# The expert layer of an audio tower with tiles of 128 sorted rows in place of 256

### What does this kernel compute?

```python
def _L1_ffn_ref(x, Wg, bg, W1, b1, W2, b2):      # x is the layer norm of h
    xf = x.reshape(-1, d)                        # 8000 x 128
    scores = softmax(xf @ Wg + bg)               # 8 experts
    sc, idx = the largest score and its expert
    for e in range(8):                           # W1[e] 128 x 512, W2[e] 512 x 128
        h = relu(xf @ W1[e] + b1[e]) @ W2[e] + b2[e]
        out = where(idx == e, h, out)
    return out * sc
h = h + _L1_ffn_ref(_layernorm(h), ...)
```

### What was edited?

The constant TILE goes from 256 to 128. What follows from it: the number of tiles goes from 40 to 72, the slots from 10240 to 9216; a tile has one block of 128 rows instead of two (S is 1), so one transpose, one addition with scale and one scatter in place of two; its matmuls, copies out of PSUM and relus have 128 columns in place of 256. The second matmuls have 128 columns as before, half as many per tile. Four chunks, four relus, and one copy of the weights (128 x 1028 values) per tile stay as they are.

```diff
-TILE = 256
+TILE = 128
 NTILES = (N + E * (TILE - 1)) // TILE
 NTILES += -NTILES % 4
```

### What did one profiled run look like?

One profiled execution on the slowest core, in us unless ns is written; L12 is line 12 of the kernel. 1 busy time (PEld: TensorE's weight loads), 2 busy tenths in 40 slices (PEclk: granted clock), 3 DMA queues, 4 the chain that ended last, 5 costly groups with the idle time before them and its releaser, 6 DMA issues. The chain is left out here.

```text
span 1777.9 us, 29279 instructions
## 1 busy us (share of the span) xinstructions
PE 1151.2 (65%) x8325; PEld 744.4 (42%) x8325; DVE 909.7 (51%) x2249; ACT 538.6 (30%) x1310; POOL 920.9 (52%) x798
## 2 busy tenths in 40 slices
PE   5379999997611128576077788888775470048886
PEld 4346666664111116455023444444433370037775
DVE  5746666665867942111165666767572370014332
ACT  2246666664100213121022222222221140014443
POOL 4844333341300667777478767676760227734443
PEclk9789999998855559888578999999998655569998
DMA  2120000000600013433613333434343482322321
GB/s 70 34 93 1 1 0 0 0 0 24 167 6 4 2 58 68 63 51 48 100 18 53 72 55 69 68 59 76 50 76 55 116 258 75 81 81 81 87 83 32
DMA packets 172485, 103.79 MB, mean 58 GB/s; under 512 B 104262, under 2 KB 165074, under 8 KB 171281
## 3 DMA queue, kind: packets, MB, share of 16 engines
q1 hardware_dynamic: 148578, 81.67, 20.5%
q0 software_dynamic: 22016, 21.10, 6.2%
q10 hardware_dynamic: 1839, 0.36, 0.1%
HBM read 53.95 MB, written 50.21 MB: 59 GB/s over the span
## 5 line engine op out<-in xcount | busy, mean ns | idle before, releaser
L1823 POOL TENSOR_TENSOR oa_prod_pool<-oa_q,oa_k 128x1680 f32<-128x1680 f32 (+7 forms) x128 | 297.1, 2359 | 45.2 <-PE oa_p_sc L1897 36.6
L665 ACT ACTIVATE at_probs<-at_p_s,at_neg_top 125x125 f32<-125x125 f32 x512 | 145.8, 373 | 116.4 <-DVE at_neg_top L739 116.3
L739 DVE TENSOR_REDUCE at_neg_top<-at_p_s 125x4 f32<-125x500 f32 x128 | 86.7, 678 | 115.2 <-PE at_p_s L541 113.8
L1926 PE MATMUL oa_p_zk<-oa_dense,oa_v_ones 125*32 125x125 f32 x1024 | 91.9, 530 | 79.7 <-DMA oa_dense<-diagonals 79.7
L2660 POOL DMA_INDIRECT out_dram<-tp_result,tp_token x80 | 81.8, 1022 | 118.2 <-DVE tp_result L2753 106.0
L541 PE MATMUL at_p_s<-at_k_heads,at_q 128*125 128x500 f32 x256 | 133.8, 603 | 4.3 <-POOL at_k_heads L474 4.3
L2173 DVE TENSOR_TENSOR oa_prod_dve<-oa_p_q,oa_k 128x1728 f32<-128x1728 f32 (+1 forms) x64 | 126.7, 2001 | 7.5 <-ACT oa_k L2070 6.4
L1438 POOL DMA_INDIRECT h_rows<-ec_y,ec_rows_out x64 | 101.1, 1579 | 24.3 <-issue 22.9
L2721 ACT ACTIVATE tp_hidden<-tp_p_hidden,tp_now 128x256 f32<-128x256 f32 x160 | 70.9, 475 | 99.4 <-PE tp_p_hidden L2685 99.4
L550 PEld LDWEIGHTS at_p_st<-ident,at_probs 125*125 125x125 f32 x512 | 75.6, 188 | 59.0 <-issue 58.3
L2433 POOL DMA_INDIRECT slot_rows<-di_rows,di_slot x64 | 76.2, 1190 | 43.9 <-issue 43.9
(11 more groups left out here) (342 smaller groups left out, 2744.3 us busy)
## 6 DMA issues: line engine op xcount, KB each, us to landing
slot_rows<-di_empty SPq DMA_DIRECT2D x1, 10320.0 KB, 39.0
tp_rows<-slot_rows SPq DMA_DIRECT2D x40, 258.0 KB, 2.7
diagonals<-oa_probs SPq DMA_DIRECT2D x16, 515.6 KB
oa_dense<-diagonals SPq DMA_DIRECT2D x16, 500.0 KB
oa_dense<-diagonals SPq DMA_DIRECT2D x16, 372.0 KB
experts<-in_m_pack_dram SPq DMA_DIRECT2D x1, 4112.0 KB, 46.1
ec_w<-in_e_w_dram SPq DMA_DIRECT2D x16, 256.0 KB, 3.5
diagonals<-at_zeros SPq DMA_DIRECT2D x2, 1953.1 KB
```

Of the source, the lines that this page charges most:

```text
L665: last = act.activation(probs[half][:, j, :], p_s[half][0:L, j * L:(j + 1) * L], ACT.Exp, bias=neg_top[:, b, h:h + 1], scale=-1.0)
L739: dve.tensor_reduce(neg_top[:, b, half * HALF:(half + 1) * HALF], p_s[half][0:L, 0:HALF * L].rearrange("n (h m) -> n h m", h=HALF), AX_X, ...
L1823: last = pool.tensor_tensor(prod_pool[SLOT[u]][:, a:e, :, lo:L], query_window(q_sb[p], e - a, lo), key_window(p, e - a, first, lo), ALU.mult)
L1926: last = pe.matmul(p_zk[32 * q:32 * q + 32, 2 * j + half, :], v_ones[p][:, b, h, :], dense[p][:, :, b * NH + h], start=True, stop=True)
```

### How long did it take before?

| | |
|---|---|
| time, median of 3 | 1776.24 us (1775.77 to 1778.94) |
| profiled execution | 1779.63 us, span 1777.9 us |
| TensorE matmuls busy | 1151.2 us, 65% |
| VectorE busy | 909.7 us, 51% |
| GpSimd busy | 920.9 us, 52% |
| ScalarE busy | 538.6 us, 30% |
| granted TensorE clock, 1600 to 1750 us | 1.00 |
| TensorE matmuls busy there, of each 50 us | 43.2 to 43.3 us |
| load of a tile's rows | 258.0 KB, 2.7 us to landing, 40 times |
| first fill of all slots | 10320.0 KB, 39.0 us to landing |

### What was expected?

The prediction took relus in a TensorE-ScalarE loop as the pace, VectorE close behind: 72 tiles of 3.05 us make 220 us, 37 more than 182, less 2 to 3 us at the ends. Forecast 1810 us, range 1794 to 1834.

### Did it help?

Run time went up by 3.8%.

The kernel with tiles of 128 rows takes 1845.95 us, median of 4 (1842.54 to 1847.8), against 1777.37 us, median of 4, for the kernel before: a ratio of 1.0384, 95% interval 1.0365 to 1.0403. It is 69 us slower. I had forecast slower by 34 us, with a range that ended at 1834 us.

A forecast was written before the change was run, and what follows sets the result against it.

The forecast's parts named there:

- The direction: Whole kernel: slower, chance 0.93; faster 0.04; within 0.2% 0.03.
- TensorE set the pace before: Last stage, tiles of 256: TensorE sets the pace of 4.56 us per tile; forty tiles make 182 us.
- What a tile pays whatever its size is now paid 72 times: Last stage: costs per tile that do not halve with 128 rows are paid by 72 tiles.
- the loop of TensorE and ScalarE: Last stage, per tile: first chunk and handover 0.4, relus 1.4, handover 0.29, second matmuls 1.0, less 0.14: about 3.0 us.
- the relus, taken at 1.4 us: ScalarE, last stage: four relus of 128 columns per tile, 369 ns each, become the pace: 1.4 us.
- VectorE, 3.1 us per tile beside it: Last stage: VectorE runs close behind, some 3.1 us per tile with additions halved; copied weights are needed one tile later.
- The clock: TensorE, last stage: the prediction has no clock term; it takes 1.0 us each for first and second matmuls.
- The ends: End of the last stage: one smaller last tile and a single last scatter give back 2 to 3 us.
- The smaller fill of the slots: Filling of the slots: it runs beside other work and gives nothing.

### Why was the prediction wrong?

The direction was right, the size was not: the kernel got 69 us slower where 34 us were forecast, because a tile took 3.57 us and not the 3.05 us of the forecast. The main cause of the loss is a loop over two tiles through VectorE's copy of the weights: moving that copy one tile earlier in VectorE's order, with every operation kept, gave back 51 of the 69 us (some 8 of them, by an estimate below, through TensorE's clock).

**TensorE set the pace before: it fits, as far as the runs go.** Of the 4.56 us of a tile TensorE was idle for 0.59, for the last relu. No run shortened TensorE's or ScalarE's work alone, so which of the two counts for more is not shown. VectorE's copy is ruled out: with tiles of 256, moving it a tile earlier left the time where it was (ratio 1.001), and in the trace before no first matmul waits for weights. The copy begins at 1662.33 us and ends at 1663.03, 0.86 us before the first matmuls that need it:

```profile
1663.89 1.89 PE L2685 MATMUL tp_p_hidden<-tp_xT,tp_now 128*128 128x256 f32 x8
```

All of TensorE's waits from 1600 to 1750 us before:

```profile
PE tp_p_y L2694 <- ACT tp_hidden L2721: 20.2, 33, 0.7
```

**What a tile pays whatever its size is now paid 72 times: right, but sized 12 us too high.** I took 3.0 us for the loop of TensorE and ScalarE with 128 rows. It measured 2.83 us with the copy of the weights moved a tile earlier, 0.17 us less, or 12 us in 72 tiles: from the start of the first matmuls to the first relu 0.43, four relus 1.14, handover 0.29, second matmuls to the next first ones 0.97. The term that was off is the relus, taken at 1.4 us. A relu does last 368 ns, but the next one starts 0.26 us after it started. That they overlap could be seen before: four relus of 256 columns took 1.77 us there, less than four times 475 ns. (The other parts were near: first relu 0.4, handover 0.29, and 1.0 us of second matmuls less an overlap of 0.14, which the rows put at 0.16.) With the copy moved a tile earlier this loop is left in charge, with VectorE close behind it; the kernel then took 1798.97 us, ratio 1.0095, some 17 us over the kernel before. So this loop accounts for half of the 34 us that I forecast, and for a quarter of the 69 us measured.

**VectorE, 3.1 us per tile beside it: the step that failed.** I added up VectorE's time for one tile, found it about as long as the other loop (3.1 and 3.0 us), took 3.05, and noted that the weights are needed one tile later as if that were slack. It is the other half of a loop. The copy for tile j+2 stands behind the finish of tile j on VectorE, and that waits for tile j's second matmuls; the first matmuls of j+2 wait for the copy, and its second ones for its relus. Once round this loop is two tiles: 3.62 us over VectorE (0.85 to the bias addition, 0.95 for finishing the tile, 0.58 for the value load, 0.70 for the copy, 0.54 to the first matmul) and 3.26 us over ScalarE and TensorE, 6.88 us in all, 3.44 us per tile. I had every part of it, and the sum over a single tile hid it. That is 0.61 us per tile above the 2.83 us of the loop of TensorE and ScalarE. The loop through the copy is the main cause: moving the copy one tile earlier, with every operation kept, took the kernel from a ratio of 1.0384 to 1.0095, 51 of the 69 us. Leaving the copies out brought no more (1.0099); four buffers without the move brought nothing (1.0386); taking 0.6 us out of the chain, by leaving out the value load ahead of the copy, brought about half of that per tile. With tiles of 256 the same loop is there and harmless: two tiles take 9.1 us there, and once round is some 8.8 us (an estimate: 9.1 less the 0.86 us between the copy's end and the first matmuls, of which 0.53 are the handover), so the copy comes in time.

**The clock: left out.** I took TensorE at full speed throughout, as before. After the change the granted clock was 0.94 over the steady part of the stage. It falls in stretches (window: us, PE busy, PEld, DVE, ACT, POOL, granted clock, ...):

```profile
1600.00:1629.00 29.00, 20.31 (x137) 17.21 (x137) 11.96 (x36) 10.96 (x42) 9.46 (x8) 1.00 0.20 55
1629.00:1658.00 29.00, 21.59 (x135) 18.85 (x135) 10.72 (x32) 11.12 (x39) 9.42 (x8) 0.88 0.19 52
1658.00:1687.00 29.00, 19.53 (x137) 16.86 (x137) 11.94 (x34) 11.07 (x42) 9.59 (x9) 1.00 0.19 55
1687.00:1716.00 29.00, 21.40 (x135) 18.69 (x135) 10.31 (x30) 10.99 (x39) 9.23 (x8) 0.88 0.19 54
```

Eight tiles at 1.00 take 28.1 to 28.3 us (1600.78 to 1629.05, 1658.90 to 1687.04), eight at 0.88 take 29.9 to 30.0 us (1629.05 to 1658.90, 1687.04 to 1717.00). That is 1.7 us in 16 tiles; taken as the clock's price it makes an estimate of 7 to 8 us in 72. No run isolated it: doubling each tile's transpose, meant to bring the clock back, left it at 0.93 and the time at a ratio of 1.0378. The full clock came back in the runs that shortened or opened the loop, so their gains hold this share too; of the 51 us some 43 are then, by this estimate, the loop's own waiting.

**The ends: small.** A smaller last tile and a single last scatter were to give 2 to 3 us. They and a shorter start give 6: the end is 3.3 us shorter and the time to the first second matmuls 2.8 us. The smaller fill of the slots gave nothing that stands out, as forecast: the last scatter of the rows starts at 1564.8 us after the change and at 1568.5 before, and in the other kernels with tiles of 128 it starts anywhere from 1564.3 to 1571.7.

Together: 18 us from the loop of TensorE and ScalarE over 72 tiles, less the ends; about 43 from the loop through the weight copy; 7 to 8 from the clock: 69 us. Only the 51 us of the last two together are measured; their split rests on the estimate above.

The Trainium skill, page "Perfetto Trace Analysis", section "Identifying the Most-Contended Engine", says to find the bottleneck by occupancy, which for VectorE it also calls a fair measure of how close it is to roofline. By occupancy VectorE would be off the list here, with 89.5 us busy of 230, 39%, close to the 40% of before (59.6 of 150); the measurement differs: moving one copy in VectorE's order gave 51 us, so a chain through VectorE set the pace. The same page's section "Summary: the profiler window per engine type" says that decoding, waiting and the spreading of a semaphore lie outside of a VectorE slice; the trace agrees, with 0.53 us between the end of the copy and the matmul that it releases.

### What carries over to other kernels?

Before a tile is made smaller, draw the loops between engines, not only each engine's sum per tile: follow a buffer from its release to its next release, count how many tiles that spans, and divide. A loop with fixed parts (a register load, a whole-buffer copy, handovers) that is hidden at one size comes out at a smaller one, and no engine then looks full. If a copy is what closes the loop, moving it a tile ahead in its engine's order opens it; more buffers without the move gave nothing here (ratio 1.0386 against 1.0384).

### What did the runs show of the hardware?

A register load on VectorE costs much more than a short operation: between the end of a tile's result and the start of the copy lie 0.57 to 0.58 us with it in most tiles after the change, and without it the copy begins right behind the result in three tiles of four (at 1663.10 us behind a result of 1662.84 to 1663.18), where the addition of 128 x 128 values takes 0.29 us. With tiles of 256, where two operations in a row make the result, 0.33 us showed before most copies.

Relus overlap: each takes 368 ns, four in a row 1.14 us, so the next one starts 0.26 us after the last one started.

After the change TensorE's granted clock fell in turns, from 1600 to 1830 us, with TensorE busy for 72% of the time (164.7 of 230 us) and no wait longer than 1.34 us. Between 1629 and 1648 us of the kernel after, the second matmuls of a tile take 1.13 us at the full level, 2.4 GHz, and 1.59 us where part of them run at the other, 1.2 GHz (start us, us, engine, operation, [idle before]):

```profile
1631.93 1.13 PE L2694 MATMUL tp_p_y<-tp_now,tp_hidden 128*128 128x128 f32 x8 [0.57 <-ACT tp_hidden L2721]
1634.30 1.91 PE L2685 MATMUL tp_p_hidden<-tp_xT,tp_now 128*128 128x128 f32 x8 [1.24 <-DVE tp_now L2737]
1636.00 0.42 PE L2675 MATMUL tp_p_xT<-ident,tp_rows 128*128 128x128 f32 x1
1636.90 1.59 PE L2694 MATMUL tp_p_y<-tp_now,tp_hidden 128*128 128x128 f32 x8 [0.49 <-ACT tp_hidden L2721]
1638.33 1.06 PE L2685 MATMUL tp_p_hidden<-tp_xT,tp_now 128*128 128x128 f32 x8
```

Here the slow matmuls come right behind a wait of 1.24 us for the weights, one of the longest; the granted clock was 1.00 from 1633 to 1634 us and 0.50 from 1635 to 1637. It isn't so each time: the next fall, at 1644 us, came behind waits of 0.80, 0.40 and 0.20 us, and behind a wait of 1.29 us that ended at 1678.22 the clock stayed at 1.00. In the kernel with the copy a tile earlier TensorE was busy 137.4 of 180 us, 76%, never waited longer than 0.7 us, and the clock stayed at 1.00. With the transpose doubled it was busy 75% (172.7 of 230), still waited up to 1.3 us, and the clock fell. With the value load ahead of the copy left out it was busy 74% (148.4 of 200), waited up to 0.7 us, and the clock stayed at 1.00. So the share of busy time alone doesn't tell these kernels apart, and the longest waits do; no run settles what the clock follows. The Trainium skill, page "TensorE: Matmul & The Clock Gate", section "A second HAM failure mode: psum-queue depth-cycling", tells of a kernel in which short idle times between groups of matmuls made the clock swing between its two levels. The trace after the change agrees as to the swing, with 0.88 and 1.00 in turn over stretches of 29 us. Short waits by themselves did not bring it about here: with the copy a tile earlier TensorE waited 62 times for up to 0.7 us in 180 us, and the clock stayed at 1.00.
